# First attention: one maximum over two tiles of scores side by side, with two double-bank buffers for scores and two single-bank buffers for exponentials

## The diff under test

Two scores tiles that follow each other go into the two halves of one PSUM tensor of two banks, and one reduction over a view of 128 x 2 x 512 writes their two maxima to neighbouring columns. The scores have two such buffers, four banks in all: the first tile of a pair waits until the reduction of the pair two before it is done, and the second waits for no reduction. The exp tiles keep two buffers of one bank: exp n waits for the exponential of tile n - 2, where before it was n - 3.

```diff
-    bST = [bank[0][:, :], bank[1][:, :], pS[0][:, 0:512]]
-    bS, bO = [pS[0][:, 512:1024], pS[1][:, 0:512], pS[1][:, 512:1024]], bank[2]
+
+    bST, bO = [bank[0][:, :], bank[1][:, :]], bank[2]
...
-    s_mx = Signal(nc, "maxima", of("scores"))
+    s_mx = Signal(nc, "maxima", of("scores")[1::2])
...
-            if n >= 3:
-                PE.wait_ge(*s_mx.at(*s_mx.marks[n - 3]))
-            M.matmul(bS[n % 3], qst[b % 2][rows, i, 128 * qb:128 * qb + 128], kst[b % 2][rows, i, :], start=True,
+            if n >= 4 and n % 2 == 0:
+                PE.wait_ge(*s_mx.at(*s_mx.marks[n // 2 - 2]))
+            M.matmul(pS[n // 2 % 2][:, 512 * (n % 2):512 * (n % 2) + 512], qst[b % 2][rows, i, 128 * qb:128 * qb + 128], kst[b % 2][rows, i, :], start=True,
...
-            if n >= 3:
-                PE.wait_ge(*s_ex.at(*s_ex.marks[n - 3]))
+            if n >= 2:
+                PE.wait_ge(*s_ex.at(*s_ex.marks[n - 2]))
...
-            M.matmul(bST[n % 3], kst[b % 2][rows, i, 128 * kb:128 * kb + 128], qst[b % 2][rows, i, :], start=True,
+            M.matmul(bST[n % 2], kst[b % 2][rows, i, 128 * kb:128 * kb + 128], qst[b % 2][rows, i, :], start=True,
...
-            S.activation(pt[n % NPT], bST[n % 3], ACT.Exp, scale=QK_SCALE).then_inc(*s_ex.inc(Gr, kb, j))
+            S.activation(pt[n % NPT], bST[n % 2], ACT.Exp, scale=QK_SCALE).then_inc(*s_ex.inc(Gr, kb, j))
...
+            if n % 2 == 0:
+                return
             col = 4 * (2 * (c // 8) + c % 2) + c % 8 // 2
...
-            V.tensor_reduce(mx[Gr % 2][:, col:col + 1], bS[n % 3], AX.X, ALU.max,
+            V.tensor_reduce(mx[Gr % 2][:, col - 1:col + 1],
+                            pS[n // 2 % 2][:, :].rearrange("p (q n) -> p q n", q=2), AX.X, ALU.max,
```

## The program it belongs to

```python
q = (x @ Wq.T + bq).reshape(Bb, Nn, H, hd).transpose(0, 2, 1, 3)   # Bb 8, Nn 512, H 16, hd 8; k and v alike
a1 = softmax(einsum('bhnd,bhmd->bhnm', q1, k1) * scale, axis=-1)   # the first 8 heads
x1 = einsum('bhnm,bhmd->bhnd', a1, v1)
a2 = softmax(einsum('bhnd,bhmd->bhnm', q2, k2) * scale, axis=-1)   # the other 8
x2 = einsum('bhnm,bhmd->bhnd', a2, v2)
out = concatenate([x1 - lv * x2, x2], axis=-1) @ Wp.T + bp
```

## Baseline

| | |
|---|---|
| time, median of 3 runs (lowest, highest) | 1557.6 us (1557.52, 1558.09) |
| the profiled execution's own time, and its span | 1566.25 us, 1564.9 us |
| TensorE busy over the span | 95% |
| VectorE busy over the span | 69% |
| ScalarE busy over the span | 61% |
| granted TensorE clock, mean | 0.975 of full speed |
| exp matmuls (L1155), first and last start | 52.3 and 473.1 us |
| maxima (L1743), first and last start | 30.0 and 442.8 us |
| from 100 to 300 us: TensorE, VectorE, ScalarE busy | 192.23, 184.75, 159.46 us of 200 |

### One profiled run, no edit

The page is one execution under the profiler, slowest core; times in us unless marked ns, Lnnn a source line. Parts: engine busy times, 40 slices in busy tenths (PEclk is TensorE's granted clock), DMA queues, the critical chain, the costliest instruction groups (busy, mean ns, idle before and its releaser), DMA issues.

```text
span 1564.9 us, 26827 instructions
## 1 busy us (share of the span) xinstructions
PE 1489.4 (95%) x8976; PEld 886.1 (57%) x8976; DVE 1083.8 (69%) x3464; ACT 951.3 (61%) x2490; POOL 784.9 (50%) x1306
## 2 busy tenths in 40 slices
PE   4999999999999999998999999999999999998999
PEld 2433433443337999884565555656565565655566
DVE  5999998999863777446667767676767766673433
ACT  4578877887765334435757767575757667673221
POOL 7433655565455775663635545463635534342322
PEclk7799999999969999999999999999999999998999
DMA  7366554555334567770000000000000000020421
GB/s 150 54 152 162 123 113 132 121 102 128 84 117 138 198 199 229 242 209 11 15 1 8 8 1 15 1 15 1 15 1 8 9 1 2 1 55 1 95 68 54
DMA packets 76925, 118.96 MB, mean 76 GB/s; under 512 B 19690, under 2 KB 40428, under 8 KB 76780
## 3 DMA queue, kind: packets, MB, share of 16 engines
q0 software_dynamic: 34848, 67.70, 17.4%
q1 hardware_dynamic: 41504, 48.76, 10.7%
q10 hardware_dynamic: 436, 0.79, 0.2%
HBM read 77.84 MB, written 39.45 MB: 75 GB/s over the span
## 4 chain that ended last, share of the span: by engine, by line
PE 63%; DVE 21%; ACT 8%; issue 3%; POOL 3%; DMA 2%; ACTq 0%; POOLq 0%; DVEq 0%
DVE mx L1743 8%; PE bank L1354 6%; ACT ar L1582 6%; PE pS L1321 6%; PE bank L1164 4%; PE bank L1334 4%; PE pS L1135 4%; PE bank L1363 4%; PE bank L1254 3%; PE pS L1240 3%; PE pS L1241 3%; PE bank L1291 3%; PE bank L1306 3%; PE bank L1402 3%; PE bank L1155 3%
## 5 line engine op out<-in xcount | busy, mean ns | idle before, releaser
L2386 POOL TENSOR_SCALAR ar<-ar,rd 128x512 f32<-128x512 f32 (+3 forms) x512 | 264.1, 535 | 307.3 <-DVE rd L2115 307.0
L1582 ACT ACTIVATE ar<-ar,nm 128x512 f32<-128x512 f32 (+3 forms) x512 | 284.9, 558 | 165.4 <-DVE nm L2106 165.1
L1743 DVE TENSOR_REDUCE mx<-pS 128x1 f32<-128x512 f32 x512 | 322.4, 682 | 30.0 <-PE pS L1135 29.9
L2106 DVE CUSTOM_DVE_ANT_0 ar<-pS,maskf 128x512 f32<-128x512 f32 (+3 forms) x512 | 228.4, 483 | 17.2 <-PE pS L1321 15.2
L1492 ACT ACTIVATE ar<-bank 128x512 f32<-128x512 f32 x342 | 196.4, 599 | 59.0 <-PE bank L1155 54.6
L1135 PE MATMUL pS<-all_r 64*128 64x512 f32 x512 | 213.4, 486 | 6.6 <-DVE mx L1743 4.6
L1334 PE MATMUL bank<-identr,all_r 128*128 128x128 f32 x1280 | 200.1, 286 | 11.7 <-ACT ar L1592 6.9
L1334 PEld LDWEIGHTS bank<-identr,all_r 128*128 128x128 f32 x1280 | 132.5, 141 | 111.7 <-issue 79.0
L1135 PEld LDWEIGHTS pS<-all_r 64*128 64x128 f32 x512 | 90.1, 192 | 150.4 <-DVE mx L1743 143.8
L1321 PE MATMUL pS<-ar 64*128 64x512 f32 (+3 forms) x1024 | 172.7, 456 | 0.0
L1354 PE MATMUL bank<-ar 128*64 128x512 f32 (+3 forms) x1024 | 153.6, 443 | 0.6 <-ACT ar L1592 0.6
(11 more groups left out here) (285 smaller groups left out, 2751.2 us busy)
## 6 DMA issues: line engine op xcount, KB each, us to landing
rows_in<-zrow SPq DMA_DIRECT2D x16, 1024.0 KB, 5.3
ar<-gd SPq DMA_DIRECT2D x16, 512.0 KB, 6.6
all_r<-dk POOLq DMA_DIRECT2D x56, 128.0 KB, 3.9
dk<-xT SPq DMA_DIRECT2D x21, 256.0 KB, 3.0
dq<-xT SPq DMA_DIRECT2D x16, 256.0 KB, 4.1
rows_out<-ar SPq DMA_DIRECT2D x32, 128.0 KB, 1.8
all_r<-dq POOLq DMA_DIRECT2D x28, 144.0 KB, 3.7
all_r<-dq POOLq DMA_DIRECT2D x28, 128.0 KB, 3.4
```

Of the source, the lines that this page charges most:

```text
L1582: S.activation(p, p, ACT.Exp, bias=nm1[:, c:c + 1], scale=-1.0, accum_out=den1[:, c:c + 1]).then_inc(*s_e1.inc(u, a))
L1743: V.tensor_reduce(mx[Gr % 2][:, col:col + 1], bS[n % 3], AX.X, ALU.max, negate=True).then_inc(*s_mx.inc(Gr, c))
L2106: V.tensor_tensor_reduce(pr_[pi][:, 0:w], pS[u % 2][:, 512 * a:512 * a + w], maskf[:, 512 - w:512], -0.125, 3e38, ALU.add, ALU.min, accum_ ...
L2386: G.tensor_scalar(p, p, rd1[:, c + a:c + a + 1], 1.0, ALU.mult, ALU.mult).then_inc(*s_p1.inc(u, a))
```

## A guess before measuring

It took VectorE and TensorE to bind together, with TensorE's round at 1.0 + 0.42 + filler 0.65 + 1.6, given as 3.65 us. Against 3.29 that added 0.36 us in each of 128 quarters, 46 us: 1604 us, between 1575 and 1632.

## Timing with the edit

Change in run time: +5.0%.

The changed kernel takes 1634.4 us (median of 8 runs, 1627.2 to 1641.0), the kernel before 1556.6 us (8 runs, 1554.9 to 1558.1): a ratio of 1.050, 95% interval 1.048 to 1.053, so about 78 us slower. The profiled execution has a span of 1632.6 us against 1564.9 us, at a granted TensorE clock of 0.976 against 0.975.

What follows compares the result with a forecast made beforehand.

Steps and rivals of the forecast that it cites:

- the two that it named: Lookahead lost twice: exp 2 waits for exp 0's exponential with pv behind it; scores 2 and 3 stand around pv.
- the shorter reductions: On VectorE, one 1024-element reduction replaces two of 512: 1.16 to 1.22 us, not 1.26, at best 10 to 20 us freed.
- The first two distances: In TensorE's round: 1.0 us from pv to scores 3, then 0.42 to the filler plus a filler of 0.65.
- the 1.6 us: TensorE, exp 0 to pv: exp 2 waits for exp 0's exponential, so pv follows after 1.6 us, not 0.9.
- The second ring: Scores 2, pv, scores 3 and the pair's reduction on TensorE and VectorE close a ring of about 3.25 us, under 3.29.
- The other side: TensorE's 0.7 us fits mostly into its waits for VectorE; the kernel ends near 1545 us; faster was given 0.08.

## Review

### Why the prediction was right in direction and wrong in size

**The main cause.** The change gives a PSUM bank of the exp tiles to the scores. A quarter of the attention, one round of TensorE, has four exp matmuls (exp 0 to 3), whose tiles ScalarE turns into exponentials, four scores matmuls, whose tiles VectorE takes the maxima of, and four pv matmuls, which multiply by the values. With two exp banks exp 2 waits until ScalarE has emptied the tile of exp 0, and pv stands behind exp 2 in TensorE's list. Taking the exp buffers from three to two in the kernel before, and nothing else, made 1554.7 us into 1629.8 us: 75 us of the 78 that the whole change costs (1556.6 to 1634.4 us). In the trace after the change exp 2 starts 0.05 to 0.17 us after the end of exp 0's exponential in each of 100 quarters, pv follows it by 0.42 us in the mean, and from exp 0 to pv it is 1.77 us in place of 1.16. With everything of the change kept and only pv placed ahead of exp 2, the kernel took 1599.7 us, 35 us less. The Trainium skill (Perfetto Trace Analysis, "Optimization Strategy") reads a gap that repeats for a stretch as a possible sign that there isn't enough PSUM for the next tile. This case's trace agrees, with TensorE idle for ScalarE ahead of the exp matmuls 105.7 us in 212 waits after the change against 19.1 us in 28 before.

**Direction: right.** The prediction said slower, because exp 2 waits for the exponential of exp 0 and pv stands behind it, and chose exactly this wait out of the two that it named.

**What the shorter reductions give: about right, and worth nothing.** It estimated 1.16 to 1.22 us for a pair in place of 1.26; the busy time is 1.22. That is 0.08 us a quarter, 10.7 us in all; its 0.1 to 0.2 us a quarter would have been 13 to 26 us, not the 10 to 20 that it wrote. VectorE spent the gain waiting for scores: with the pairing taken out and all else kept, the kernel took 1627.1 us, which is not resolved from 1634.4.

**The size: wrong.** It gave 1604 us, at most 1632; 1634.4 was measured. It summed a round of TensorE as pv to scores 3 and scores 3 to exp 0, 2.07 us together, and 1.6 us from exp 0 to pv, and took that as 3.65 us in place of 3.29. The first two distances hold: 2.04 us measured in the mean. The step that failed is the 1.6 us. It was read from one quarter, in which ScalarE was free when exp 0's tile came and began its exponential 0.54 us after exp 0 had started. The mean from exp 0 to pv after the change is 1.77 us: of 100 quarters 48 are below 1.65 us and 20 at 1.95 us or more. In 56 of them the exponential begins at most 0.6 us after exp 0, and pv comes after 1.61 us in the mean; in 34 ScalarE has other work between the exponentials of exp 3 and exp 0 (in 22 of them layer norm, in 12 a projected tile to take out of PSUM), and it is 2.00 us; in the other ten it is 1.88 us. Here is one of the quarters with layer norm, with ScalarE and TensorE of the kernel after:

```profile
311.81 0.59 ACT L1498 COPY oT<-bank 128x512 f32<-128x512 f32 x1 [0.51 <-PE bank L1164]
312.29 0.60 ACT L1492 ACTIVATE ar<-bank 128x512 f32<-128x512 f32 x1
312.78 0.87 ACT L1462 ACTIVATE xn<-x,ln_nm,ln_rs 128x128 f32<-128x128 f32 x2
313.55 1.08 ACT L1492 ACTIVATE ar<-bank 128x512 f32<-128x512 f32 x2
```

```profile
312.63 0.50 PE L1155 MATMUL bank<-all_r 64*128 64x512 f32 x1
...
314.19 0.49 PE L1155 MATMUL bank<-all_r 64*128 64x512 f32 x1 [0.28 <-ACT ar L1492]
314.62 1.06 PE L1164 MATMUL bank<-ar 128*32 128x512 f32 x8
```

Exp 0 starts at 312.63, but its exponential only at 313.55: a copy of the outputs had delayed the exponential of exp 3 to 312.29, and 0.87 us of layer norm stand behind that. So exp 2 waits until 314.19, and pv comes 1.99 us after exp 0. With three buffers such pieces of ScalarE work had slack, since exp 2 started 0.54 us before the end of exp 0's exponential in the mean; with two they stand inside the round. The trace of the kernel before already held the mean: there the exponential of exp 0 began 0.72 us after exp 0 (117 quarters), and with 0.60 us for it and the prediction's own 0.04 us to exp 2 and 0.4 us to pv that makes 1.76 us, close to the 1.77 measured.

The 0.17 us a quarter (1.77 less 1.6) are 22 us in 128 quarters. The rest of the miss of 30 us is small pieces: the other two distances, 2.04 for 2.07 us, about 4 us the other way; 2.07 and 1.6 taken as 3.65, about 3 us; 3.85 us a round over the whole attention against 3.81 between 60 and 440 us, about 5 us; and the medians, which lie 5 us farther apart than the two traces' quarters do.

**The second ring: not the limit, as said.** The prediction named scores 2, pv, scores 3, their double reduction and scores 2 of the next quarter as another closed chain, of about 3.25 us (the terms that it lists add up to 3.1). After the change scores 2 starts 0.45 us ahead of exp 2 in the mean, so it is not what holds pv back. With the pairing taken out the kernel took 1627.1 us, as said; with scores 3 moved ahead of pv it took 1644.7 us, no gain. A cost of the pairing is resolved only where the exp wait is relaxed: with pv ahead of exp 2 the paired kernel took 1599.7 us and the unpaired one 1589.9. That this ring makes the difference is likely, but not shown.

**The other side (TensorE's new wait fits into its old waits for VectorE, 1545 us): refuted.** The old waits for VectorE ahead of the scores matmuls, 148.4 us, were nearly all idle time of the weight loads (143.8 us), as ahead of scores 3 while pv's matmuls ran. The scores matmuls themselves had only 6.6 us of idle time before them, by the page of the kernel before:

```profile
L1135 PE MATMUL pS<-all_r 64*128 64x512 f32 x512 | 213.4, 486 | 6.6 <-DVE mx L1743 4.6
L1135 PEld LDWEIGHTS pS<-all_r 64*128 64x128 f32 x512 | 90.1, 192 | 150.4 <-DVE mx L1743 143.8
```

### What to carry to other kernels

Before a bank is moved from one use to another, find for both uses what stands behind the waiting instruction in its engine's list; here exp 2 started 0.57 us later after exp 0 (1.35 in place of 0.78 us in the mean), and the round grew by the same 0.57 us, because pv stood behind it. The price of a buffer is to be read over a whole stretch, not from one clean quarter: all that the emptying engine does in between (here layer norm and other tiles to take out of PSUM) joins the round once the slack is gone. And merging two reductions saved only 0.04 us a pair on VectorE, little beside a lost buffer.

### What the runs showed of the hardware

The record of a 128 x 1024 reduction from PSUM is 1221 ns long in the mean, that of a 128 x 512 one 682 ns. But records of short ones that follow each other overlap, and together they hold the engine only 0.63 us each (322.4 us for 512), so that the merge saves 42 ns of busy time a pair and not the 143 ns that the means suggest. A matmul that waited for a bank started 0.05 us after the end of the exponential that emptied it (exp 2 after the change, the median of 100 quarters). Two matmuls on different halves of the rows start together (exp 0 and scores 0, both at 309.00); moving scores 3 ahead of pv parts such a pair, and the kernel was about 10 us slower, though what share of that comes from the parting alone was not measured.
